# Key products of two heads side by side for all four batches, and score matmuls on alternating row halves

## The edit

y is written twice side by side, so that one transpose of each batch gives it on both row halves; ACT copies the result once rounded to the one-pass type and once in full, and DVE writes the difference into the lower half of the rounded copy. The separate pair transposes, and the cut before the transposes, are gone. Each key matmul now takes a high or a low part of the matrices of two heads side by side, in the one-pass type, against the odd tokens of four batches (256 columns). The heads of a batch lie on the two row halves of `g_sb`, so the score tile of a batch is made by two matmuls of 64 rows and 256 columns, one on each row half, into different banks; both causal matmuls come first. DVE reads and writes the maxima and the diagonal in the changed order of heads, and its subtraction of the low part comes after the slots of the group before.

```diff
@@ -95,7 +95,8 @@
         qkv_u = sb("qkv_u", [P, 3, 2 * P], U32)
         qkv_high = sb("qkv_high", [P, 3, 2 * P])
         qkv_low = sb("qkv_low", [P, 3, 2 * P])
-        a_bd = sb("a_bd", [P, H, P])
+        a_high = sb("a_high", [P, 4, P])
+        a_low = sb("a_low", [P, 4, P])
         wo_sb = sb("wo_sb", [P, 2, D])
         bo_bc = sb("bo_bc", [P, D])
         gate_bd = sb("gate_bd", [P, 2 * NE])
...
@@ -129,11 +130,10 @@
         st_b = sb("st_b", [P, GB, 6])
         mv_b = sb("mv_b", [P, GB, 2])
         rs_b = sb("rs_b", [P, 2, GB])
-        y_tok = sb("y_tok", [P, GB, D])
-        y_parts = sb("y_parts", [P, GB, 2, D])
+        y_tok = sb("y_tok", [P, GB, 2, D])
         parts_t = sb("parts_t", [P, GB, P])
-        y_t = sb("y_t", [P, NP, P])
-        g_sb = sb("g_sb", [P, H, NP, HALF])
+        y_t = sb("y_t", [P, GB, P])
+        g_sb = sb("g_sb", [P, 4, GB, HALF])
         k_even = sb("k_even", [P, 2, GB, HALF])
         qk_prod = sb("qk_prod", [P, 2, GB, HALF])
         diag_s = sb("diag_s", [HALF, GB, H])
...
@@ -439,7 +438,7 @@
             step(pool.tensor_copy(rev_e[:], tmp_i[:, 16:32]))
             step(pool.tensor_scalar(base_e[:], rev_e[:], -float(REG), float(NE * REG), ALU.mult, ALU.add))
             step(pool.iota(dest[:], pattern=[[NTOK, 2], [1, GB]], base=0, channel_multiplier=NB))
-            step(pool.memset(y_tok[:, :, D - 1:D], 1.0))
+            step(pool.memset(y_tok[:, :, :, D - 1:D], 1.0))
             step(pool.memset(v_odd[:], 0.0))
             for par in range(2):
                 step(pool.memset(v_odd[par * HALF:(par + 1) * HALF, :, :, par, DH:DH + 1], 1.0))
...
@@ -646,27 +645,24 @@
                     last = mm(ps_tok[:, p * P:(p + 1) * P], hs[:, p, :], w2_bd[:], start=(p == 0))
                 last.then_inc(w2_psum, 1)
 
-            def att_y(g):
+            def turn_y(g):
+
                 wait(pe, y_ready, g + 1)
-                pair_transposes(ps_g0, y_tok).then_inc(y_psum, 1)
-
-            def turn_parts(g):
-                wait(pe, y_split, g + 1)
                 wait(pe, v_ready[3], g)
                 wait(pe, slot_ready, g - 1)
                 for b in range(GB):
-                    last = pe.transpose(ps_g1[:, b * P:(b + 1) * P], y_parts[:, b, :, :].rearrange("p i f -> p (i f)"),
-                                        ident[:])
+                    last = pe.transpose(ps_g1[:, b * P:(b + 1) * P],
+                                        y_tok[:, b, :, :].rearrange("p i f -> p (i f)"), ident[:])
                 last.then_inc(parts_psum, 1)
 
             def keys(g, i):
 
                 wait(pe, yt_ready, g + 1)
-                if i == 1:
-                    wait(pe, parts_ready, g + 1)
-                for h in range(4):
-                    last = mm(ps_g[i][:, h * P:(h + 1) * P], a_bd[:, 4 * i + h, :], y_t[:, :, HALF:P],
-                              start=(h == 0))
+                wait(pe, parts_ready, g + 1)
+                for r in (2 * i, 2 * i + 1):
+                    for w in (a_high, a_low):
+                        last = mm(ps_g[i][:, r % 2 * 2 * P:(r % 2 + 1) * 2 * P], w[:, r, :].bitcast(F32R),
+                                  parts_t[:, :, HALF:P].bitcast(F32R), start=(r == 2 * i and w is a_high))
                 last.then_inc(g_psum[i], 1)
 
             def both_parts(out, part, i, cols, start):
...
@@ -716,10 +712,14 @@
                     wait(pe, g_ready[1], g + 1)
                 else:
                     wait(pe, sub_ready[0], g + 1)
+                for c in range(2):
+                    mm(ps_scores[:, c, :], ident_b[:], causal[:], stop=False)
                 for par in range(2):
-                    at = slice(par * D, (par + 1) * D)
-                    mm(ps_scores[:, par, :], ident_b[:], causal[:], stop=False)
-                    last = mm(ps_scores[:, par, :], y_t[at, p, 0:P], g_sb[at, :, p, :], start=False)
+                    b = 2 * p + par
+                    for c in range(2):
+                        at = slice(c * D, (c + 1) * D)
+                        last = mm(ps_scores[:, c, par * 2 * P:(par + 1) * 2 * P], y_t[at, b, :], g_sb[at, :, b, :],
+                                  start=False)
                 last.then_inc(s_psum[p], 1)
 
             def turn_probs(g, b):
...
@@ -729,7 +729,8 @@
 
                 wait(pe, (diag_ready, pt_ready[0], pt_ready[1], zt_ready[0])[b], g + 1)
                 for j in range(4):
-                    last = pe.transpose(ps_pt[:, j * P:(j + 1) * P], probs[:, p, par, j * P:(j + 1) * P], ident[:])
+                    c, at = j // 2, (2 * par + j % 2) * P
+                    last = pe.transpose(ps_pt[:, j * P:(j + 1) * P], probs[:, p, c, at:at + P], ident[:])
                 last.then_inc(pt_psum, 1)
 
             def attend(g, b):
...
@@ -831,8 +831,7 @@
                 turn_probs(g, 3)
                 project_out(g, 0)
                 if there(g, 1):
-                    att_y(g + 1)
-                    turn_parts(g + 1)
+                    turn_y(g + 1)
                 attend(g, 2)
                 attend(g, 3)
                 if there(g, 1):
...
@@ -952,12 +951,8 @@
 
             act.wait_ge(pe_const, 5)
             act.wait_ge(pool_const, PC)
-            for r in range(4):
-                bank = (ps_scores if r < 2 else ps_z)[:, r % 2, 0:2 * D]
-                for i in range(2):
-                    at = slice(i * D, (i + 1) * D)
-                    last = act.activation(a_bd[at, r::4, i * D:(i + 1) * D],
-                                          bank[at, :].rearrange("p (c f) -> p c f", c=2), ACT.Copy)
+            for i, banks in enumerate((ps_scores, ps_z)):
+                last = act.activation(a_high[:, 2 * i:2 * i + 2, :].bitcast(F32R), banks[:, :, 0:2 * D], ACT.Copy)
             last.then_inc(act_const, 1)
             act.wait_ge(dve_const, DVE_CONSTS)
 
...
@@ -986,20 +981,17 @@
                 wait(act, exp_ready, g * 3 + 2)
                 act.activation(en1[:], en1[:], ACT.Exp, scale=-1.0).then_inc(exp_ready, 1)
 
-            def att_yt(g):
-                wait(act, y_psum, g + 1)
-                wait(act, s_psum[1], g)
-                src = ps_g0[:, 0:2 * P].rearrange("p (c t) -> p c t", c=NP)
-                act.activation(y_t[:], src, ACT.Copy).then_inc(yt_ready, 1)
-
-            def turn_parts(g):
+            def turn_y(g):
+
                 wait(act, parts_psum, g + 1)
                 act.activation(parts_t[:].rearrange("p b t -> p (b t)").bitcast(F32R), ps_g1[:], ACT.Copy)\
-                   .then_inc(parts_ready, 1)
+                   .then_inc(y_high, 1)
+                wait(act, s_psum[1], g)
+                act.activation(y_t[:].rearrange("p b t -> p (b t)"), ps_g1[:], ACT.Copy).then_inc(yt_ready, 1)
 
             def keys(g, i):
                 wait(act, g_psum[i], g + 1)
-                act.activation(g_sb[:, 4 * i:4 * i + 4, :, :].rearrange("p h c k -> p (h c k)"),
+                act.activation(g_sb[:, 2 * i:2 * i + 2, :, :].rearrange("p r b k -> p (r b k)"),
                                ps_g[i][:], ACT.Copy).then_inc(g_ready[i], 1)
 
             def even_k(g, c):
...
@@ -1201,6 +1191,12 @@
             step(dve.tensor_scalar(qkv_u[:], qkv_w[:].bitcast(U32), HIGH_BITS, None, ALU.bitwise_and))
             dve.tensor_copy(qkv_high[:].bitcast(F32R), qkv_u[:].bitcast(F32))
             step(dve.tensor_tensor(qkv_low[:].bitcast(F32R), qkv_w[:], qkv_u[:].bitcast(F32), ALU.subtract))
+            dve.wait_ge(act_const, 1)
+            for i, banks in enumerate((ps_scores, ps_z)):
+                at = slice(2 * i, 2 * i + 2)
+                ins = dve.tensor_tensor(a_low[:, at, :].bitcast(F32R), banks[:, :, 0:2 * D], a_high[:, at, :],
+                                        ALU.subtract)
+            step(ins)
             assert n == DVE_CONSTS
 
 
...
@@ -1263,18 +1259,20 @@
                 stats_of(g, lambda b: h_tok[:, b, :], st_b, mv_b, sems_b)
 
             def y_norm(g):
-                wait(dve, y_psum, g)
-                norm(g, lambda b: h_tok[:, b, :], mv_b, rs_b, y_tok, D - 1, sems_b)
+                wait(dve, parts_psum, g)
+                wait(dve, b_rstd, g * 2 + 2)
+                for b in range(GB):
+                    ins = dve.tensor_scalar(y_tok[:, b, :, 0:D - 1],
+                                            h_tok[:, b, 0:D - 1].unsqueeze(1).broadcast_to([P, 2, D - 1]),
+                                            mv_b[:, b, 0:1], rs_b[:, 1, b:b + 1], ALU.subtract, ALU.mult)
+                ins.then_inc(y_ready, 1)
 
             def split_y(g):
 
-                wait(dve, y_ready, g + 1)
-                wait(dve, parts_psum, g)
-                dve.tensor_scalar(y_parts[:, :, 0, :].bitcast(U32), y_tok[:].bitcast(U32), HIGH_BITS, None,
-                                  ALU.bitwise_and).then_inc(y_cut, 1)
-                dve.wait_ge(y_cut, g + 1)
-                dve.tensor_tensor(y_parts[:, :, 1, :], y_tok[:], y_parts[:, :, 0, :], ALU.subtract)\
```

(42 more changed lines are left out.)

## The program it belongs to

```python
h = h + attn(_layernorm(h))          # h: 64 x 128 x 64
q = jnp.einsum('bsm,hmd->bshd', x, W_Q) + b_Q
k = jnp.einsum('bsm,hmd->bshd', x, W_K) + b_K
v = jnp.einsum('bsm,hmd->bshd', x, W_V) + b_V
scores = jnp.einsum('bqhd,bkhd->bhqk', q, k) / jnp.sqrt(32.)
allowed = (j < i) & (j % 2 == 1) | (i == j)      # query i, key j
scores = jnp.where(allowed, scores, -jnp.inf)
pattern = jax.nn.softmax(scores, axis=-1)
z = jnp.einsum('bkhd,bhqk->bqhd', v, pattern)
return jnp.einsum('bqhd,hdm->bqm', z, W_O) + b_O
```

## The kernel as it stood

| what | value |
| --- | --- |
| time, median of three runs | 1051.86 us (1044.84 to 1051.93) |
| the profiled execution's span | 1056.5 us |
| PE busy | 812.9 us, 77% |
| PE weight loads busy | 624.0 us, 59% |
| DVE busy | 508.3 us, 48% |
| ACT busy | 309.1 us, 29% |
| chain that ended last, by engine | PE 63%, DVE 13%, issue 8%, ACT 7% |
| the same by line, on PE at line 581 | bank 18%, ps_scores 17%, ps_z 15% |
| score matmuls, busy | 125.2 us, 128 instructions of 1077 ns |
| key matmuls (y_t, a_bd), busy | 56.9 us, 256 instructions of 414 ns |
| the causal matmuls, busy | 35.8 us, 64 instructions of 560 ns |

### Profiler output for the unedited kernel

How to read it: one execution, slowest core, us unless ns; L and a number is a source line. 1 busy time by engine, 2 the same in 40 slices (tenths; PEclk the granted TensorE clock), 3 DMA queues, 4 the chain that set the end, 5 groups by cost and what they waited for, 6 DMA issues and landing times.

```text
span 1056.5 us, 15752 instructions
## 1 busy us (share of the span) xinstructions
PE 812.9 (77%) x3848; PEld 624.0 (59%) x3849; DVE 508.3 (48%) x1690; ACT 309.1 (29%) x758; POOL 406.6 (38%) x527
## 2 busy tenths in 40 slices
PE   0388888988888898988888898888873278988820
PEld 0258575675857576675857567585742267777620
DVE  0634556564655656474565746465545022222213
ACT  0233332332333233233323233233320133333310
POOL 6101051432505053241605243250414267777770
PEclk9975565756556565656656565655655598888965
DMA  2800010100101010110101010000000333332108
GB/s 59 146 15 21 1 41 0 40 17 23 35 5 40 0 40 1 39 30 10 40 0 40 0 40 17 23 15 5 20 0 29 89 88 90 89 91 79 45 26 241
DMA packets 73057, 43.18 MB, mean 41 GB/s; under 512 B 31242, under 2 KB 66058, under 8 KB 73034
## 3 DMA queue, kind: packets, MB, share of 16 engines
q1 hardware_dynamic: 63178, 29.12, 11.9%
q0 software_dynamic: 8704, 13.26, 3.7%
q10 hardware_dynamic: 1152, 0.53, 0.2%
HBM read 25.41 MB, written 17.47 MB: 41 GB/s over the span
## 4 chain that ended last, share of the span: by engine, by line
PE 63%; DVE 13%; issue 8%; ACT 7%; POOL 3%; SPq 3%; DMA 2%; DVEq 0%; POOLq 0%; ACTq 0%
PE bank L581 18%; PE ps_scores L581 17%; PE ps_z L581 15%; PE bank L732 5%; PE bank L752 2%; DVE row_max L1300 2%; DVE probs L1310 2%; PE bank L886 2%; PE bank L906 2%; PE bank L658 2%; ACT v_even L1021 1%; DVE pv_even L1342 1%; DVE zn L1346 1%; POOL expert_out L569 1%; SPq L369 1%
## 5 line engine op out<-in xcount | busy, mean ns | idle before, releaser
L569 POOL DMA_INDIRECT expert_out<-y_rows,ends x144 | 137.9, 958 | 66.1 <-issue 40.4
L528 POOL DMA_INDIRECT sorted_rows<-rows,slot_u x128 | 126.7, 990 | 53.1 <-issue 40.0
L495 POOL COPY picked_before<-picked_all 128x16 bf16<-128x16 bf16 x16 | 3.1, 196 | 365.8 <-DVE picked L1410 365.8
L581 PE MATMUL ps_scores<-g_sb,y_t 64*128 64x512 f32 x128 | 125.2, 1077 | 0.0
L581 PEld LDWEIGHTS ps_z<-v_odd,probs_t 128*128 128x128 f32 x512 | 113.1, 334 | 0.6 <-issue 0.6
L581 PE MATMUL ps_z<-v_odd,probs_t 128*128 128x66 f32 x512 | 112.8, 415 | 0.5 <-DVE resid L1352 0.5
L1300 DVE TENSOR_REDUCE row_max<-ps_scores 128x16 f32<-128x1024 f32 x32 | 39.2, 1225 | 100.7 <-PE ps_scores L581 100.7
L732 PE MATMUL bank<-ident,probs 128*128 128x128 f32 x256 | 69.7, 428 | 21.9 <-ACT zt L1040 12.5
L732 PEld LDWEIGHTS bank<-ident,probs 128*128 128x128 f32 x256 | 48.3, 221 | 34.2 <-issue 31.0
L1034 ACT ACTIVATE probs_t<-bank 128x512 f32<-128x512 f32 x64 | 38.1, 595 | 70.8 <-PE bank L732 70.1
L487 POOL TENSOR_TENSOR resid<-h_tok,bo_bc 128x256 f32 (+1 forms) x16 | 11.6, 724 | 122.7 <-DVE h_tok L1259 122.7
(11 more groups left out here) (227 smaller groups left out, 1707.6 us busy)
## 6 DMA issues: line engine op xcount, KB each, us to landing
x_rows<-sorted_rows SPq DMA_DIRECT2D x144, 65.0 KB
rel_sb<-_fside_BSS_rel_dist_dram SPq DMA_DIRECT2D x32, 128.0 KB
ids_sb<-in_x_dram SPq DMA_DIRECT2D x16, 200.0 KB
expert_out<-y_rows,ends POOLq DMA_INDIRECT x144, 2.2
ew<-in_L_ffn_w_dram SPq DMA_DIRECT2D x4, 512.0 KB, 10.6
sorted_rows<-rows,slot_u POOLq DMA_INDIRECT x128
ew<-expert_out SPq DMA_DIRECT2D x4, 512.0 KB
ew_high<-expert_out SPq DMA_DIRECT2D x4, 512.0 KB
```

Source lines behind the costliest of these rows:

```text
L528: pool.indirect_dma_start(sorted_rows, bass.IndirectOffsetOnAxis(ap=slot_u[:, k, b:b + 1], axis=0), rows[:, k, b, :], None).then_inc(rows_ ...
L569: pool.indirect_dma_start(expert_out, bass.IndirectOffsetOnAxis(ap=ends[:, q, u, 1:2].bitcast(U32), axis=0), y_rows[:, q, u, :], None).the ...
L581: return pe.matmul(out, lhsT, rhs, start=start, stop=stop, skip_group_check=True)
```

## On the chip

Change in run time: -7.0%.

| | before | after |
| --- | --- | --- |
| time, median | 1048.35 us (1044.74 to 1051.93, 4 runs) | 972.03 us (970.36 to 978.85, 4 runs) |
| ratio, with its 95% interval | 1 | 0.9296 (0.9237 to 0.9354) |
| span of the profiled execution | 1056.5 us | 971.7 us |
| score matmuls, busy | 125.2 us | 47.6 us |
| VectorE's row maxima, idle before them | 100.7 us | 17.4 us |

The kernel is 76 us faster by the medians, and 7.0% by the ratio.

A forecast was written before the change was run, and what follows sets the result against it. TensorE was taken as the bound, with 63% of the chain at a granted clock of 0.5 in most slices. Scores 3.0, keys 1.2, less 0.3 gave 3.9 us per group, times about 15 groups 58 us: 994 us, range 970 to 1028.

The forecast's parts named there:

- Nothing overlaps, because the causal matmul stands between the halves: Score matmuls: the 128-row causal matmul between the row halves keeps the two 2.0 us products apart; 5.1 us in all.
- Five steps of 0.5 us for the two products of a block, 2.5 us for 4.0, 3.0 us per group: Scores: eight 256-column instructions alternating in pairs between row halves partly overlap, saving 1.5 us, twice per group.
- the lower end of its range: Whole kernel: 970 us, if the granted clock rises in the denser scores.
- Keys: 1.2 us per group: Key matmuls: eight one-pass instructions take 1.7 us for 3.2 us; of 1.5 us less, 1.2 counted because of ACT's copies.
- the upper end of its range: Whole kernel: 1028 us, if the clock stays low where it stood at 1.00, from 427 to 432 us.
- the case of no gain at all: Scores and keys: halves don't overlap, extra loads cost, shorter keys no longer raise the clock: 1056 us; slower 0.03.
- The vanished pair transposes give nothing: Transposes of y: the removed pair transposes fell into a wait for DVE's slots, so their removal gains nothing.
- the 0.2 to 0.4 us forecast for the wider norm and copy: Path from y to the keys: ACT's wider copy and the wider norm cost 0.2 to 0.4 us per group.
- The group's length: Whole group: taken as 44.3 us before the change, of which 3.9 us was to be saved.
- 3.0 + 1.2 - 0.3 = 3.9 us per group: Sum per group: scores 3.0 us and keys 1.2 us gained, wider copy and norm 0.3 us lost.

## Afterwards

### Why the prediction was right or wrong

The forecast was 994 us with a range of 970 to 1028 us; 972.03 us was measured, for 1048.35 us before. The direction and the main mechanism were right, the time lies 2 us inside the range, and the split between the terms was wrong. In what follows the low clock is a granted clock of 0.5 and the high one of 1.0.

**The main cause.** Before, the causal matmul of the second bank, which adds the mask and uses all 128 rows of the array, stood between two score matmuls that use 64 rows each, on different halves. Nothing overlapped: a block of two causal matmuls and two score products (four instructions) took 5.1 us at the low clock. With both causal matmuls first, the two halves run abreast and the block takes 3.0 us at the low clock and 1.6 us at the high one. Two runs show that this order carries the whole gain. With the changed kernel's score matmuls put back behind their own causal matmul, and all else of the change kept, the kernel took 1057.77 us, 1.0117 of the kernel before (1.0040 to 1.0194). With nothing but the causal matmul moved in the kernel before, it took 951.92 us, ratio 0.9061 (0.8997 to 0.9125), less than the whole change reaches.

**"Nothing overlaps, because the causal matmul stands between the halves": right.** This was read from the 2.0 us for which each half's product held TensorE, and from the setup's products on different row strips, which start 0.02 us apart. With both causal matmuls first and the four instructions of one half all ahead of those of the other, the kernel took 967.88 us, within 1% of the changed kernel: it is what stands between the halves that counts, not the alternation. The Trainium skill's page "TensorEngine Tiling (Array Packing)", section "Key Properties", says that a change of the tiling mode drains the engine while different tiles run in parallel; the traces agree, with 5.1 us for the block where a full-height matmul is in the middle and 3.0 us where it isn't. They don't tell the matmul's height from its other part, that the second half's products are added to its result; no run had a 64-row matmul there.

**"Five steps of 0.5 us for the two products of a block, 2.5 us for 4.0, 3.0 us per group": mis-sized.** Both halves overlap in full, not only the second instruction of one with the first of the other: the eight instructions started as four pairs 0.44 us apart and took 2.0 us. That is 2.1 us per block, 4.2 us per group, at one and the same clock. The second part of the error was to price both blocks at the low clock. Shorter blocks came with a higher clock in them: the second block ran at the high clock in 12 of 14 groups and took 1.77 us on the mean for 5.05 us. Together the blocks gave 5.56 us per group. The prediction tied the lower end of its range, 970 us, to a clock that rises in the denser scores; it did rise, and the time came 2 us above that end.

**"Keys: 1.2 us per group": wrong in sign.** The keys did fall, from 3.24 to 1.89 us, but the even tokens' query and key products behind them grew by 0.72 us, the value products by 0.91 us and the diagonal's sums by 0.29 us. Two things took the gain. VectorE reached its products of the even tokens only after 1.1 us of work on the expert weights, so TensorE waited for it. And the granted clock, 0.97 in the stretch behind the full-type keys before, stayed low through the values in half of the groups: 0.50 in the one that was looked at, and 6.0 us for 4.0. The prediction had named this loss, but only for the upper end of its range and for the case of no gain at all; its sum left it out. With the keys back in the full type and all else of the change kept, the kernel took 961.91 us (ratio 0.9143, 0.9073 to 0.9212), 10 us less than with the one-pass keys. With VectorE's products first, 943.10 us with the one-pass keys and 942.90 us with the old ones: no gain from them there either (the old ones in the kernel before, with both causal matmuls first).

**"The vanished pair transposes give nothing": right.** They had stood in a wait for VectorE's routing work: the stretch up to the transposes of y gave 0.17 us. The stretch from there to the keys grew by 0.29 us, from 4.19 to 4.48 us, as the 0.2 to 0.4 us forecast for the wider norm and copy.

**The group's length: a slip.** I took 44.3 us from two entries of the chain; the first of them began 1.6 us inside a score block. From first block to first block the 14 groups average 46.8 us. The slip changed nothing in the sum, which went by differences.

So 3.0 + 1.2 - 0.3 = 3.9 us per group was forecast, and in the profiled executions 5.6 us was found. The score blocks gave 5.56 and the stretch behind them 0.82; the keys gave 1.35 and what follows them took back 1.92; the path from y to the keys took 0.29, and the other two stretches together gave 0.09. By the medians it is nearer 5.0 us. The two errors, in the scores and behind the keys, have opposite signs, and that the time stayed inside the range is in part luck: with VectorE's products first it was 943.10 us, below it.

What stays open: what decides, from group to group, whether the clock rises before the values or after them. The runs show which stretches were at which clock, not why; no run changed the activity alone. Open too is whether a matmul of 64 rows between the halves would end the overlap as the full-height one did.

### What to carry to other kernels

Look between matmuls that use different row halves: a full-height matmul there, here a mask of 0.5 us, cost this kernel 2.1 us of overlap per block and with the clock 95 us of 1047 us, and moving it took two lines. Before a change that brings several things, run the smallest of them alone. A cheaper step on TensorE is not a gain until the stretch behind it is read too, both for the engine that now ends last and for the granted clock.

### What the runs showed of the hardware that was not expected

Matmuls on the second row half started beside those of the first although four instructions of the first half stood ahead of them in the program: eight instructions started in four pairs, at 437.32, 437.92, 438.36 and 438.76 us, and the kernel took 967.88 us against 972.03 us with the halves alternating. The pairs are taken to have one instruction of either half, because one half alone started one instruction every 0.44 us. The Trainium skill's page "TensorE: Matmul & The Clock Gate", section "The mechanism", says that matmuls start and end in program order; by this reading the trace does not agree, for matmuls on different halves.

TensorE was busy for 7.65 of 7.70 us in the values and diagonal of one group at a granted clock of 0.50, the lower level of 1.2 GHz, after keys in the one-pass type. The same stretch behind full-type keys had 0.97, but behind the one-pass keys of the next group it had 1.00 with TensorE busy for 4.50 of 5.00 us. So neither a full busy share nor the type of the keys alone set the clock here; what did is open. (The ends of matmuls are modelled in the profile, so a busy share is a rough figure.)
